# Relative attention: from a loop over sequences to one unrolled sequence of slots over 64 pairs of heads

## The diff under test

The loop over sequences is replaced by unrolled code over 67 slots, numbered -2 to 64, for 64 pairs of heads (8 sequences x 8 pairs). In slot s TensorE makes the scores of pair s+1 (four matmuls that alternate between the two halves of the array's rows, into two banks), multiplies pair s-1 with its values, projects queries and keys of pair s+2, turns pair s round, and then does at most one job more: one value projection for the next sequence (the last four slots of a sequence), or one half of the output projection of the sequence before (slots 2 and 3 of a sequence). The jobs share one bank. The scale is multiplied into the query weights once, so that queries and keys leave their bank in one ScalarE copy. Buffers grow accordingly. Of the removed lines only a few are shown here; the rest stand in the kernel above.

```diff
-    BUF = 4
-    T_LAG, AV_LAG = 3, 4
...
+    PAIRS = B * NBLK
+    QRING, PRING = 4, 3
...
-        prob = c.sb("rel_prob", [P, BUF, TPB, N])
...
+        qkT = c.sb("rel_qkT", [P, QRING, 2, N])
+        v = c.sb("rel_v", [P, 2, TPB, VC])
+        prob = c.sb("rel_prob", [P, PRING, HPB, TPB, N])
+        probT = c.sb("rel_probT", [P, 2, HPB, TPB, N])
+        oT = c.sb("rel_oT", [P, 2 * NBLK, N])
+        nmax, z, rz = (c.sb("rel_" + n, [P, PRING, HPB, TPB]) for n in ("nmax", "z", "rz"))
...
-        s_bank, pt_bank = (lambda h: c.bank[h % 2]), (lambda h: c.bank[2 + h % 2])
-        o_bank, y_bank = (lambda blk: c.bank[4 + blk % 2]), c.bank[6]
-        q_bank, k_bank = (lambda i: c.bank[(0, 7)[i % 2]][:, 0:N]), (lambda i: c.bank[(1, 6)[i % 2]][:, 0:N])
+        s_bank = lambda k, j: c.bank[2 * (k % 2) + j]
+        pt_bank = lambda j: c.bank[4 + j]
+        o_bank, shared = c.bank[6][:, 0:N], c.bank[7]
         halves = lambda bank: bank[:, :].rearrange("p (t n) -> p t n", t=TPB)
 
-            with engine.Fori(0, B - 1) as b:
-                body(b, True)
-            body(B - 1, False)
...
+        def jobs_of(slot):
+            jobs = [("qk", slot + 2)] if slot + 2 < PAIRS else []
+            if slot < 1:
+                jobs += [("v", 2 * (slot + 1) + n) for n in range(2) if slot >= -1]
+            elif slot % NBLK >= NBLK - VSTEPS and slot < PAIRS - NBLK:
+                jobs.append(("v", (slot // NBLK + 1) * VSTEPS + slot % NBLK - (NBLK - VSTEPS)))
+            if slot >= NBLK and slot % NBLK in (2, 3) and slot < PAIRS:
+                jobs.append(("y", (slot // NBLK - 1) * TPB + slot % NBLK - 2))
+            if slot == PAIRS:
+                jobs += [("y", (B - 1) * TPB + t) for t in range(TPB)]
+            return jobs
+        SLOTS = range(-2, PAIRS + 1)
+        order = [job for slot in SLOTS for job in jobs_of(slot)]
+        before = dict(zip(order[1:], order))
...
+            pool.tensor_scalar(wq[:, :, :], wq[:, :, :], SCALE, 1.0, ALU.mult, ALU.mult).then_inc(scaled, 1)
...
+            def take_shared(job):
+                kind, n = before.get(job, (None, 0))
+                if kind == "qk":
+                    pe.wait_ge(qk_ready, n + 1)
+                if kind == "v":
+                    pe.wait_ge(v_ready, n + 1)
+                if kind == "y":
+                    pe.wait_ge(y_added, n + 1)
+            def project(k):
+                take_shared(("qk", k))
+                x = c.xnT[:, (k // NBLK) * N:(k // NBLK + 1) * N]
+                pe.matmul(shared[:, 0:N], wq[:, k % NBLK, :], x, start=True, stop=True)
+                pe.matmul(shared[:, N:2 * N], wk[:, k % NBLK, :], x, start=True, stop=True).then_inc(qk_proj, 1)
+            def project_v(n):
+                take_shared(("v", n))
+                b, t, cc = n // VSTEPS, n % VSTEPS // NV, n % NV
+                pe.matmul(shared[:, :], c.xnT[:, b * N + t * P:b * N + (t + 1) * P], wv[:, cc * CH:(cc + 1) * CH],
+                          start=True, stop=True).then_inc(v_proj, 1)
+            def output(n):
+                take_shared(("y", n))
+                b, t = n // TPB, n % TPB
+                for i in range(NBLK):
+                    if i == 0:
+                        pe.wait_ge(o_read, b * NBLK + NBLK - 1)
+                    if i == NBLK - 1:
+                        pe.wait_ge(o_read, (b + 1) * NBLK)
+                    ins = pe.matmul(shared[:, 0:D], oT[:, (b % 2) * NBLK + i, t * P:(t + 1) * P], wo[:, i, :],
+                                    start=(i == 0), stop=(i == NBLK - 1))
+                ins.then_inc(y_done, 1)
+            def scores(k):
+                pe.wait_ge(qk_ready, k + 1)
+                if k >= 2:
+                    pe.wait_ge(max_done, (k - 1) * HPB)
+                for t in range(TPB):
+                    for j in range(HPB):
+                        r = j * HD
+                        ins = pe.matmul(s_bank(k, j)[:, t * N:(t + 1) * N], qkT[r:r + HD, k % QRING, 0, t * P:(t + 1) * P],
+                                        qkT[r:r + HD, k % QRING, 1, :], start=True, stop=True)
+                        if t == TPB - 1:
+                            ins.then_inc(s_done, 1)
+            def weigh(k):
+                b = k // NBLK
+                if k % NBLK == 0:
+                    pe.wait_ge(v_ready, (b + 1) * VSTEPS)
+                if k >= 1:
+                    pe.wait_ge(o_read, k)
+                pe.wait_ge(pt_read_act, k + 1)
+                pe.wait_ge(pt_read_dve, k + 1)
+                for kt in range(TPB):
+                    for j in range(HPB):
+                        h = k % NBLK * HPB + j
+                        ins = pe.matmul(o_bank[j * HD:(j + 1) * HD, :], v[:, b % 2, kt, h * HD:(h + 1) * HD],
+                                        probT[:, k % 2, j, kt, :], start=(kt == 0), stop=(kt == TPB - 1))
+                ins.then_inc(av_done, 1)
+            def turn(k):
+                for j, read in enumerate((pt_read_act, pt_read_dve)):
+                    pe.wait_ge(p_done, k * HPB + j + 1)
+                    if k >= 1:
+                        pe.wait_ge(read, k)
+                    for kt in range(TPB):
                         for t in range(TPB):
...
+                            ins = pe.transpose(pt_bank(j)[:, kt * N + t * P:kt * N + (t + 1) * P],
+                                               prob[:, k % PRING, j, t, kt * P:(kt + 1) * P], c.ident[:, :])
+                    ins.then_inc(pt_done, 1)
+            for slot in SLOTS:
+                if 0 <= slot + 1 < PAIRS:
+                    scores(slot + 1)
+                if 0 <= slot - 1:
+                    weigh(slot - 1)
+                for kind, n in jobs_of(slot):
+                    if kind == "qk":
+                        project(n)
+                if 0 <= slot < PAIRS:
+                    turn(slot)
+                for kind, n in jobs_of(slot):
+                    if kind == "v":
+                        project_v(n)
+                    if kind == "y":
+                        output(n)
 
...
+            def exponentials(k, j):
+                act.wait_ge(max_done, k * HPB + j + 1)
+                for t in range(TPB):
+                    part = prob[:, k % PRING, j, t, :]
+                    ins = act.activation(part, part, ACT.Exp, bias=nmax[:, k % PRING, j, t:t + 1], scale=-1.0,
+                                         accum_out=z[:, k % PRING, j, t:t + 1])
+                ins.then_inc(exp_done, 1)
+            for slot in SLOTS:
+                for kind, n in jobs_of(slot - 1):
+                    if kind == "v":
+                        act.wait_ge(v_proj, n + 1)
+                        b, t, cc = n // VSTEPS, n % VSTEPS // NV, n % NV
+                        act.activation(v[:, b % 2, t, cc * CH:(cc + 1) * CH], shared[:, :], ACT.Copy).then_inc(v_ready, 1)
+                if 0 <= slot + 1 < PAIRS:
+                    exponentials(slot + 1, 0)
+                if slot + 2 < PAIRS:
+                    act.wait_ge(qk_proj, slot + 3)
+                    act.activation(qkT[:, (slot + 2) % QRING, :, :], halves(shared), ACT.Copy).then_inc(qk_ready, 1)
+                if 0 <= slot + 1 < PAIRS:
+                    exponentials(slot + 1, 1)
+                if 0 <= slot < PAIRS:
+                    act.wait_ge(pt_done, slot * HPB + 1)
+                    act.activation(probT[:, slot % 2, 0, :, :], halves(pt_bank(0)), ACT.Copy).then_inc(pt_read_act, 1)
 
...
+            def maximum(k, j):
+                dve.wait_ge(s_done, k * HPB + j + 1)
+                if k >= PRING:
+                    dve.wait_ge(pt_done, (k - PRING) * HPB + j + 1)
+                for t in range(TPB):
+                    u = P - P * t
+                    ins = dve.tensor_tensor_reduce(prob[:, k % PRING, j, t, :], s_bank(k, j)[:, t * N:(t + 1) * N],
+                                                   c.rel_bias[:, k % NBLK * HPB + j, u:u + N], -1.0, 3e38,
+                                                   ALU.add, ALU.min, nmax[:, k % PRING, j, t:t + 1])
+                ins.then_inc(max_done, 1)
+            def inverse(k, j):
+                dve.wait_ge(exp_done, k * HPB + j + 1)
+                dve.reciprocal(rz[:, k % PRING, j, :], z[:, k % PRING, j, :]).then_inc(rz_done, 1)
+            for slot in SLOTS:
+                for kind, n in jobs_of(slot - 1):
+                    if kind == "y":
+                        if n == 0:
+                            dve.wait_ge(xbo_done, CHUNKS)
+                        dve.wait_ge(y_done, n + 1)
+                        dve.tensor_tensor(c.x[:, n, :], c.x[:, n, :], shared[:, 0:D], ALU.add).then_inc(y_added, 1)
+                if 0 <= slot + 1 < PAIRS:
+                    maximum(slot + 1, 0)
+                    maximum(slot + 1, 1)
+                if 0 <= slot - 1:
+                    dve.wait_ge(av_done, slot)
+                    dve.tensor_copy(oT[:, (slot - 1) % (2 * NBLK), :], o_bank).then_inc(o_read, 1)
```

(139 more changed lines are left out.)

## The computation

```python
def _L1_attn_b_ref(x, Wq, Wkv, Wo, bo, rel_emb):      # x: (8, 256, 128)
    scale = d ** (-0.5)                               # d = 64, h = 16
    q = (x @ Wq).reshape(b, n, h, d).transpose(0, 2, 1, 3)
    k, v = jnp.split(x @ Wkv, 2, axis=-1)             # k and v as q
    dots = jnp.einsum('bhid,bhjd->bhij', q, k) * scale
    dots = dots + _rel_bias(rel_emb, n)[None]         # one 256 x 256 bias for each head
    attn = jax.nn.softmax(dots, axis=-1)
    out = jnp.einsum('bhij,bhjd->bhid', attn, v)
    out = out.transpose(0, 2, 1, 3).reshape(b, n, h * d)
    return out @ Wo + bo

x = x + _L1_attn_b_ref(_layernorm(x, axis=-1), ...)   # the seventh layer; the eighth is a mixture of experts
```

## Baseline

| | before |
|---|---|
| time, median of 3 runs | 1483.68 us (1483.19 to 1491.18) |
| profiled execution: time / span | 1484.28 us / 1482.1 us |
| TensorE matmul, whole span | 1193.1 us busy, 81% |
| VectorE, ScalarE, GpSimd, whole span | 755.5, 677.4, 484.4 us busy |
| first query projection of the layer | starts at 946.3 us |
| layer's score reductions, first and last | start at 957.3 and 1338.6 us |
| granted TensorE clock, mean of the span | 0.881 |

### Profiler output for the unedited kernel

One profiled execution on the slowest core, in us unless ns is written; L12 is line 12 of the kernel. 1 busy time (PEld: TensorE's weight loads), 2 busy tenths in 40 slices (PEclk: granted clock), 3 DMA queues, 4 the chain that ended last, 5 costly groups with the idle time before them and its releaser, 6 DMA issues. The chain is left out here.

```text
span 1482.1 us, 23208 instructions
## 1 busy us (share of the span) xinstructions
PE 1193.1 (81%) x6014; PEld 797.9 (54%) x6015; DVE 755.5 (51%) x2419; ACT 677.4 (46%) x1978; POOL 484.4 (33%) x629
## 2 busy tenths in 40 slices
PE   5549982899999995199835877599999999996884
PEld 2427761555555554167624655366666666664563
DVE  5672226546666644722267722564455545556622
ACT  4324431567777762044334433355446554652431
POOL 0017752102221110177500565133223322424473
PEclk9669995579999996599958799699999999997898
DMA  3401113000000004011121111200000000002113
GB/s 129 150 6 48 51 41 94 0 1 1 1 0 0 1 1 150 6 49 51 40 64 63 66 46 47 81 1 0 0 0 0 0 0 0 0 1 100 40 50 82
DMA packets 42354, 54.11 MB, mean 37 GB/s; under 512 B 7073, under 2 KB 36225, under 8 KB 41137
## 3 DMA queue, kind: packets, MB, share of 16 engines
q1 hardware_dynamic: 34096, 36.54, 7.4%
q0 software_dynamic: 8192, 16.79, 4.3%
HBM read 39.65 MB, written 13.66 MB: 36 GB/s over the span
## 5 line engine op out<-in xcount | busy, mean ns | idle before, releaser
L1647 POOL TENSOR_SCALAR rel_prob<-rel_prob,rel_rz 128x256 f32<-128x256 f32 x256 | 119.1, 478 | 273.1 <-DVE rel_rz L1815 272.5
L1764 ACT ACTIVATE rel_prob<-rel_prob,rel_nmax 128x256 f32<-128x256 f32 x256 | 128.0, 500 | 141.5 <-DVE rel_nmax L1806 141.5
L914 DVE TENSOR_TENSOR moe_hidden<-bank,moe_silu 128x352 f32<-128x352 f32 (+1 forms) x128 | 62.4, 487 | 251.6 <-ACT moe_silu L780 251.6
L715 PE MATMUL bank<-moe_wu,moe_xgT 128*128 x512 | 176.2, 468 | 0.9 <-DVE moe_hidden L914 0.8
L615 POOL DMA_INDIRECT moe_xg<-moe_tokens,moe_source x128 | 125.5, 980 | 149.1 <-DVE moe_source L897 111.3
L621 POOL DMA_INDIRECT moe_results<-moe_y,moe_target x128 | 125.7, 982 | 73.5 <-DVE moe_y L920 55.5
L1806 DVE CUSTOM_DVE_ANT_0 rel_prob<-bank,rel_bias 128x256 f32<-128x256 f32 x256 | 98.1, 421 | 98.4 <-PE bank L1681 98.4
L1681 PE MATMUL bank<-rel_kT,rel_qT 64*128 64x256 f32 x512 | 144.3, 402 | 0.6 <-ACT rel_kT L1753 0.6
L1296 PE MATMUL bank<-foc_prob,foc_v 128*32 128x256 f32 x512 | 138.0, 397 | 1.7 <-ACT foc_prob L1369 1.7
L248 PE MATMUL bank<-identity,stream_n 128*128 128x128 f32 x128 | 34.9, 433 | 126.7 <-DVE stream_n L207 73.0
L1450 DVE TENSOR_REDUCE foc_nmax<-bank 128x2 f32<-128x512 f32 x128 | 88.5, 691 | 92.7 <-PE bank L1265 88.2
(11 more groups left out here) (304 smaller groups left out, 2266.5 us busy)
## 6 DMA issues: line engine op xcount, KB each, us to landing
moe_back<-moe_results SPq DMA_DIRECT2D x24, 256.0 KB, 4.2
moe_wu<-in_ffn_up SPq DMA_DIRECT2D x2, 2816.0 KB, 9.5
moe_wu<-in_ffn_up SPq DMA_DIRECT2D x2, 2048.0 KB, 8.4
rel_flip<-rel_table SPq DMA_DIRECT2D x1, 3072.0 KB, 10.5
moe_wd<-in_ffn_down SPq DMA_DIRECT2D x2, 1536.0 KB, 13.8
moe_tokens<-stream_n SPq DMA_DIRECT2D x8, 256.0 KB, 8.4
moe_xg<-moe_tokens,moe_source POOLq DMA_INDIRECT x128, 2.5
moe_results<-moe_y,moe_target POOLq DMA_INDIRECT x128, 2.3
```

Source lines behind the costliest of these rows:

```text
L715: ins = pe.matmul(c.bank[2 * half + t % 2][:, 0:F], xgT[t % 2][:, :], w, start=True, stop=True)
L1647: ins = pool.tensor_scalar(prob[:, k, t, :], prob[:, k, t, :], rz[:, k, t:t + 1], 1.0, ALU.mult, ALU.mult)
L1764: ins = act.activation(prob[:, k, t, :], prob[:, k, t, :], ACT.Exp, bias=nmax[:, k, t:t + 1], scale=-1.0, accum_out=z[:, k, t:t + 1])
```

## On the chip

Change in run time: -4.7%.

| | before | after |
|---|---|---|
| time, median | 1483.95 us (1483.19 to 1491.18, 4 runs) | 1415.72 us (1409.08 to 1423.68, 4 runs) |
| ratio to before | | 0.9532, 95% interval 0.9475 to 0.959 |
| profiled execution: time / span | 1484.28 / 1482.1 us | 1416.0 / 1414.2 us |
| layer's first statistics record to first score reduction | 932.1 to 957.3: 25.2 us | 932.2 to 952.0: 19.8 us |
| first to last score reduction | 957.3 to 1338.6: 381.3 us | 952.0 to 1270.6: 318.6 us |

The kernel is 4.7% faster. The three stretches give 5.4 + 62.7 - 0.3 = 67.8 us of the 67.9 us by which the spans differ, so the whole gain lies inside the layer.

A forecast was written before the change was run, and what follows sets the result against it. TensorE was taken to bound the layer: 5.0 us of work plus 0.2 us of waits a pair, 333 us for 64 pairs, some 10 us for filling and emptying, about 47 us saved: 1437 us, 8 in 10 between 1420 and 1486.

The forecast's parts named there:

- TensorE sets the pace: In the layer, TensorE's matmuls are busy for 49.4 of 50 us, VectorE 25.9, ScalarE 26.5, so TensorE's work counts.
- alternating halves of rows overlap as halves of columns did: In the scores, matmuls alternating between row halves overlap like the product's column halves: 1.06 us a pair instead of 2.12.
- 5.2 us for a pair: TensorE's time for a pair of heads in the layer: 5.0 us of work plus 0.2 us for waits.
- 333 us for 64 pairs: The layer's pair work on TensorE: 64 pairs at 5.2 us each, before filling and emptying the pipeline.
- some 10 us more for filling and emptying: At the layer's pipeline ends, filling and emptying cost some 10 us, more than the old start, at a lower clock.
- the forecast's saving of 47 us: The layer, 392 us before from first projection to last reduction, becomes about 47 us shorter.
- The way to the other side: In the scores, row halves don't overlap; a pair stays near 6.1 us, shared-bank queueing eats the rest: about 1492 us.

## Review

### Why the prediction was right in its mechanism and too small in its size

**Main cause.** The layer was bound by TensorE (busy for 49.40 of 50 us before and 49.33 after), and the change took 1.06 us of TensorE time from each of 64 pairs of heads, 68 us by this sum; the kernel became 68.2 us faster (1483.95 to 1415.72). One head's scores use 64 of the array's rows. Made together, the scores of two heads run side by side in the two halves and take 1.06 us for both, as one head did before. With the new slots kept and the second head's scores moved behind the next product, the kernel took 1490.27 us, ratio 0.9981 to the kernel before. Inside the layer that gave back 65.5 of the 67.8 us; the new slots alone are worth the other 2.3 us, so part of the agreement between 68 and 68.2 us is chance. With the group kept whole but both heads put in the same half of the rows, the pair's scores took 1.92 us and the kernel 1475.7 us. So 0.86 us of the 1.06 is overlap, and by the same rows 0.20 us comes from one group instead of two.

The Trainium skill, "TensorE: Matmul & The Clock Gate", section "Why this matters for your kernels", says that matmuls in different row groups run at once with starts at most 4 ns apart; the trace agrees that they run at once, with two score records starting within about 10 ns. Section "The mechanism" of the same page of the Trainium skill has matmuls start and end in program order. A run with both matmuls of one head ahead of both of the other does not bear that out here: the second head's first matmul still started beside the first head's first, and the stretch from first to last score reduction was 318.8 us against 318.6 us.

**The new order was needed to cash it in.** The pairing alone, in the old loop, brought 1467.49 us, ratio 0.9859: TensorE idled for up to 1.04 us in front of 49 of the 64 products, 46.2 us in all, because the turned weights were still being copied out. In the kernel before these waits were 0.9 us. After the change the next pair's scores stand between turns and product, and other projections too. In the changed kernel the turns of one slot end before 1107.29, the copies of VectorE and ScalarE follow, and the product comes a slot later (VectorE's copy, ScalarE's copy, and the product):

```profile
1107.49 0.69 DVE L1811 COPY rel_probT<-bank 128x512 f32<-128x512 f32 x1 [0.85 <-PE bank L1724]
1108.10 0.58 ACT L1772 ACTIVATE rel_probT<-bank 128x512 f32<-128x512 f32 x1
...
1109.39 0.44 PE L1713 MATMUL bank<-rel_probT,rel_v 128*64 128x256 f32 x2
```

With the product moved right behind the turns the wait returned, at 2.05 us in a slot, and the kernel took 1583.93 us. Neither half of the change brings the gain: less work without the order 1.4%, the order without less work nothing that the time of the kernel shows, both 4.7%.

**Point by point.** The forecast was 1437 us in a range of 1420 to 1486; 1415.72 us lies below it.

- That TensorE sets the pace, and that alternating halves of rows overlap as halves of columns did: right, 1.06 us for a pair's scores, as forecast.
- "5.2 us for a pair": this term was too large. Over 62 slots it was 5.01 us (957.49 to 1268.39, the last rows below). The turns were put at 2 x 0.59 = 1.18 us and took 0.87 us, or 0.97 us where scores follow. The 0.59 was read between groups of scores and products; in the same kernel, between two projections, a head's turns took 0.43 us (1092.13 to 1092.56, the first rows below), and after the change they stand behind projections. That the neighbours make the difference is read from the rows; no run changed them alone. Waits were put at 0.2 us a pair and came to (0.41 + 0.26) / 8 = 0.08 in the sequence read. Against this, the projections, and the value and output jobs together, were put at 0.88 us each and took 0.97 us and a mean of (4 x 0.95 + 2 x 1.87) / 8 = 0.94 us (slots of 4.96 and 5.88 us against 4.01).
- "333 us for 64 pairs" and some 10 us more for filling and emptying: this step failed as well, as it counts the ends twice. Between the slot that makes the second pair's scores and the slot that makes the last pair's lie 62 slots, not 64; what comes before and behind is filling and emptying. From first projection to last reduction it took 10.4 us of filling, 310.9 us for 62 slots, and 2.2 us: 323.5 us (947.1 to 1270.6), where the forecast's saving of 47 us meant 345 us. Two slots too many are 10.4 us, and 62 times the pair's 0.19 us too much is 11.5 us; together they are the 21 us missing. With either one put right the forecast would have been some 1426 us, with both some 1415. Filling and emptying themselves were 12.6 us, about as forecast.

The first rows are of the kernel before (L1709 is the turns, L1666 a projection), the last of the changed kernel (L1669 is the first projection, L1697 the scores of the second and of the last pair):

```profile
1092.13 0.60 PE L1709 MATMUL bank<-identity,rel_prob 128*128 128x128 f32 x4
1092.56 0.60 PE L1666 MATMUL bank<-stream_nT,rel_wq 128*128 x2
```

```profile
947.12 1.19 PE L1669 MATMUL bank<-stream_nT,rel_wq 128*128 128x256 f32 x2 [0.73 <-issue]
...
957.49 1.13 PE L1697 MATMUL bank<-rel_qkT 64*128 64x256 f32 x8
...
1268.39 1.14 PE L1697 MATMUL bank<-rel_qkT 64*128 64x256 f32 x8
```

- The way to the other side, halves of rows that do not overlap, put at 1492 us with queueing behind the shared bank: it did not occur. The 1490.27 us of the run with the second head's scores moved behind the product lie close to it, but partly by luck: that run also makes two groups of the scores, its profile has 10 us more outside the layer, and the queueing did not come (TensorE's waits in front of the value projections, which use the shared bank, were 2.7 us in all, as after the change). With both heads in the same half of the rows, which is the danger itself, the kernel took 1475.7 us. So the danger was priced some 16 us too high.

### What to carry to other kernels

Where a matmul contracts over 64 rows and TensorE binds the stretch, two of them for the two halves of the rows belong in one group: here two heads' scores took the 1.06 us of one. Such a saving in work is only worth what the order lets through, so put independent matmuls between the turns and the product that waits for their copies: here the product moved right behind its turns took the kernel from 1415.72 to 1583.93 us. In a forecast, read the cost of a group where it has the neighbours that it will have: a head's turns took 0.43 us between projections and 0.59 us between scores and products. And count either the slots between the first and last event or all slots, and add filling and emptying only to the former.

### What the runs showed of the hardware that was not expected

- Two matmuls in different halves of the rows ran side by side even with another matmul of the first half between them in the program: 318.8 us for the stretch with the heads one behind the other, 318.6 us with them alternating.
- A group of scores has about 0.20 us beside its records (four records 1.06 us, eight in the same half 1.92 us; an estimate from these two). The Trainium skill, "TensorEngine Tiling (Array Packing)", section "Key Properties", says that a change of tiling mode drains the engine; the 0.20 us for a group of scores is in line with that, but no run here separates it from other costs of a new group.
- A wait can cost twice. With the product right behind its turns, TensorE waited some 2 us in most slots and the mean granted clock of the layer's middle fell from 1.00 to 0.92. In 9 of 64 slots the product behind the wait took 1.5 us or more instead of 1.01; in one of them the granted clock was 0.50 (1.2 GHz) from 0.8 us behind its start. Behind most waits of the same length it took 1.01 or 1.02 us.
